# Gated linear attention and a channel mix on 8 cores: the order of the gate products and of two scalings of Wo

## The chip, the cores and the metric

One Trainium2 chip, 8 cores, one batch row of the input on each core. The same program runs on all of them, and they share nothing. The time is the device time in microseconds of the slowest core. The kernel before takes 1440.0 us (median of 3 runs, 1439.02 to 1440.31).

## The reference

For each batch row, x is 4096 tokens of 1024 features. The layer is a gated linear attention with 4 heads (key width 256, value width 512), then a layer norm on the sum with x; then a channel mix, and again a layer norm on the sum.

```
q, k = heads(x @ Wq) * 256**-0.5, heads(x @ Wk)
v = heads(x @ Wv)
gk = heads(log_sigmoid(x @ gk_w1 @ gk_w2 + gk_b2) / 16)
S_t = S_{t-1} * exp(gk_t)[:, None] + k_t[:, None] * v_t[None, :]
o_t = q_t @ S_t
o = o * rsqrt(mean(o*o) + 1e-5) * g_norm_w * silu(x @ Wg)
x1 = layernorm(x + o @ Wo)
xr, xk = mu_r*x1 + (1-mu_r)*x1_prev, mu_k*x1 + (1-mu_k)*x1_prev
out = layernorm(x1 + sigmoid(xr @ W_r) * (relu(xk @ W_k)**2 @ W_v))
```

## The kernel before, in words

The 4096 tokens are 16 tiles of 256 (numbered 0 to 15), each of two chunks of 128. The kernel has two stages. In the first the attention runs tile by tile, and its gated output goes to memory. Tile 15 is the seam: its scan is interleaved with the first products by Wo. In the second stage the output product, the two norms and the channel mix run tile by tile.

Each engine has a program of its own, written out by hand in its order; the engines wait for each other on semaphores only. So the order in which a block's code stands is the order in which that engine does it, and an instruction that waits holds up all behind it on its engine.

In the loop over tiles 1 to 14 each tile i has eight slots n, one for each chunk and head. In a slot TensorE does two blocks of the next tile's projections (V in slots 0 to 3, keys in 4 and 5, queries in 6 and 7), then the scan of this tile's head n (`scan_out`, L559: one product of values and masked scores, L567, and two of state and queries, L573), its two state products (`scan_state`, L587), and one G block of the next head (`g_unit`, whose products stand at L513 as those of V do). The scores of a chunk (L555) stand between the two blocks of slots 0 and 4.

The decay's logits of the next tile are made by `gate_product` (L503), four parts of two products 128x256, each into one bank of 512 columns. In the kernel before two parts stand ahead of the first V block of slot 0 and two ahead of the second. ScalarE empties each with an Exp (`u_part`, L838), then takes the Ln of each half of the result (`ln_part`, L845); it copies V blocks (`v_out`, L866), squares the scan's output with a sum (`square_o`, L883) and applies Silu to the G block (`silu`, L873). Exp and Ln are served by one loaded table and Silu by another; copy and square are done under either. The table loads are not in the code; the compiler puts them in front of the activation that needs one.

All parts, V, G, key and query blocks take their PSUM bank from one ring of four (`Ring`, `P.take`): the take number m gets the bank of take m-4 and waits until that one has been emptied. A tile takes 28 banks. The scan's output has a bank of its own, so that each `scan_out` waits for the DVE's `gate` (L1146) of the head before.

The DVE does the mask of the scores (L1107), the state update (L1129), the gate (L1146), the cast of the state (L1138), the cumulated decays of the next tile (L1064, in slots 1 and 2) and the key and query scalings. Wo is multiplied by the norm's weight in place, in eight pieces: seven on the DVE (`scale_wo`, L1154) and one on ScalarE. `scale_wo(n, r)` is the piece r of column half n. In tile 15 TensorE does one quarter of a Wo product (`output_part`, L597) in every slot; in slot 2 the first of column half 1 waits for `scale_wo(1, 2)`:

```
if n == 2:
    t.wait_ge(*at("vwo", 1, 2))
    t.wait_ge(*at("awo", 3))
```

Of the kernel before, what the change touches and what calls it, by code (L numbers as in the profile page):

```python
# [20 lines left out]
class Table:  # L21
# [12 lines left out]
    def did(self, name, *key):  # L34
        self.count[name] += 1
        self.value[(name,) + key] = self.count[name]
        return self.handle[name], 1
# [6 lines left out]
    def at(self, name, *key):  # L44
        if not self.known:
            return self.handle[name], 1
        return self.handle[name], self.value[(name,) + key]
# [42 lines left out]
def build(tb_, known):  # L90
# [25 lines left out]
    with ExitStack() as ES:  # L116
# [81 lines left out]
        def bank(n, a=0, b=512):  # L198
            return PS[:, n * 512 + a:n * 512 + b]
# [8 lines left out]
        did, landed, at, place = tb_.did, tb_.landed, tb_.at, tb_.place  # L208
        block = ES.enter_context(nc.Block())

        def decays(i):
            return (F1b, F2b) if i == 1 else (F1, F2)

        def slots(i):

            if i == 0:
                return [(0, 0), (0, 1), (1, 0), (0, 2), (1, 1), (0, 3), (1, 2), (1, 3)]
            return [(c, h) for c in range(2) for h in range(4)]
# [254 lines left out]
        def _(t):  # L473
            P = Ring([0, 1, 2, 3])
# [18 lines left out]
            def gate_product(i, p, b, before):  # L493
                place["gk", i, p] = b
                if p == 0:
                    t.wait_ge(*at("vz", i))
                    if i == 0:
                        t.wait_ge(*at("vb", 5))
                if before:
                    t.wait_ge(*at(*before))  # L500
                for e in range(2):
                    m = 2 * p + e
                    mm = t.matmul(bank(b, e * 256, e * 256 + 256), GW2[:, m * 128:(m + 1) * 128], ZB[:, :],  # L503
                                  start=True, stop=True)
                mm.then_inc(*did("pgk", i, p))
# [99 lines left out]
            for n in range(4):  # L605
                b, before = P.take(("av", n // 2, n % 2, 0))
                place["v", n // 2, n % 2, 0] = b
                banks.append(b)
            for tile in range(2):
                for kp in range(4):  # L610
# [4 lines left out]
                    for c in range(2):  # L615
                        n = 2 * tile + c
# [59 lines left out]
            P, O = P2, O2  # L676
# [22 lines left out]
            P = Ring(order)  # L699
# [4 lines left out]
            for i in range(1, NT - 1):  # L704
                nxt = i + 1
                for n, (c, h) in enumerate(slots(i)):
                    if n == 0:
                        for p in range(2):
                            b, before = P.take(("au", nxt, p))
                            gate_product(nxt, p, b, before)  # L710
                    if n < 4:
                        v_unit(nxt, n // 2, 2 * (n % 2))
                    elif n < 6:
                        k_unit(nxt, 2 * (n - 4))
                    else:
                        q_unit(nxt, 2 * (n - 6))
                    if h == 0:
                        scores(i, c)
                    if n == 0:
                        for p in range(2, 4):  # L720
                            b, before = P.take(("au", nxt, p))
                            gate_product(nxt, p, b, before)
                    if n < 4:
                        v_unit(nxt, n // 2, 2 * (n % 2) + 1)
                    elif n < 6:
                        k_unit(nxt, 2 * (n - 4) + 1)
                    else:
                        q_unit(nxt, 2 * (n - 6) + 1)
                    scan_out(i, c, h)
                    scan_state(i, c, h)  # L730
                    if n == 5 and i + 2 < NT:
                        z_product(i + 2)
                    if n < 7:
                        g_unit(i, *slots(i)[n + 1])
                    else:
                        g_unit(nxt, 0, 0)

            freed = dict(zip(P.banks, P.freed))
            P = Ring([0, 1])
# [90 lines left out]
        def _(a):  # L830
            def u_part(i, p):
                Fa, _ = decays(i)
                a.wait_ge(*at("pgk", i, p))
                if p == 0 and i >= 2:
                    a.wait_ge(*at("vk", i - 1, 3))
                if p == 0 and i == 2:
                    a.wait_ge(*at("vk", 0, 3))
                a.activation(Fa[:, p * 512:(p + 1) * 512], bank(place.get(("gk", i, p), 0)), AF.Exp,  # L838
                             scale=-1.0).then_inc(*did("au", i, p))

            def ln_part(i, q):
                Fa, _ = decays(i)
                if q == 0:
                    a.wait_ge(*at("au", i, 3))
                a.activation(Fa[:, q * 1024:(q + 1) * 1024], Fa[:, q * 1024:(q + 1) * 1024], AF.Ln,  # L845
                             bias=1.0).then_inc(*did("aln", i, q))

# [74 lines left out]
            for i in range(1, NT - 1):  # L922
                nxt = i + 1
                for n, (c, h) in enumerate(slots(i)):
                    if n == 0:
                        u_part(nxt, 0)
                        u_part(nxt, 1)
                    if n < 4:
                        v_out(nxt, n // 2, 2 * (n % 2))
                    if n == 0:  # L930
                        u_part(nxt, 2)
                        u_part(nxt, 3)
                    if n < 4:
                        v_out(nxt, n // 2, 2 * (n % 2) + 1)
                    square_o(i, c, h)
                    if n == 0:
                        ln_part(nxt, 0)
                        ln_part(nxt, 1)
                    if n == 3:
                        exps(nxt)  # L940
                    if n < 7:
                        silu(i, *slots(i)[n + 1])
                    else:
                        silu(nxt, 0, 0)
# [72 lines left out]
            n = 2 * LAST + 1  # L1017
# [12 lines left out]
        def _(v):  # L1030
# [118 lines left out]
            def scale_wo(n, r):  # L1149

                if r == 0:
                    v.wait_ge(*at("wo%d" % n, 0))
                ap = WO[:, n * 8192:(n + 1) * 8192].rearrange("p (q r f) -> p q r f", q=4, r=4)[:, :, r, :]
                v.tensor_scalar(ap, ap, gnw[r], None, ALU.mult).then_inc(*did("vwo", n, r))  # L1154
# [25 lines left out]
            for i in range(1, NT - 1):  # L1180
                nxt = i + 1
# [90 lines left out]
            for n, (c, h) in enumerate(slots(LAST)):  # L1272
                if n < 2:
                    mask(LAST, n)
                state(LAST, c, h)
                if n == 7:
                    residual(0, 1)
                gate(LAST, c, h)
                state_cast(LAST, c, h)
                if n < 2:  # L1280
                    scale_wo(1, 1 + n)
                if n == 3:
                    residual(0, 0)
                if n == 6:
                    y_norm(0, 0)
# [19 lines left out]
            n = 2 * LAST + 1  # L1305
            b = place.get(("f", LAST, 1), 0)
# [85 lines left out]
```

## Time and profile before

| what | value |
|---|---|
| median of the runs (3) | 1440.0 us |
| the profiled execution | 1440.9 us |
| its span, slowest core (core 6) | 1439.0 us |
| spans of the eight cores | 1434.8 us (core 0) to 1439.0 us |
| TensorE busy | 1401.1 us, 97% |
| VectorE (DVE) busy | 873.5 us, 61% |
| ScalarE (ACT) busy | 618.0 us, 43% |
| GpSimd (POOL) busy | 234.5 us, 16% |
| mean granted TensorE clock of each core | 0.995 to 0.997 |

The span runs from the first to the last instruction of a core; the execution's time has some 2 us more around it. The busy share of TensorE is an average over the whole program: the few places in which it stands still are found in the rows in order of time.

The order of the costliest groups on the profile's page, as far as they meet the change: the scan's state update on the DVE (744 ns each), the gate on the DVE (750 ns), Silu and square on ScalarE (597 and 596 ns), the V copy (586 ns).

### The profile page before, as it was taken

The numbers are of one execution on the slowest core, as the hardware profiler recorded it, in microseconds if no ns is written. First come the engines' busy times: TensorE is split into PE (matmuls) and PEld (weight loads), VectorE is DVE, ScalarE is ACT, GpSimd is POOL, SyncE is SP. The second block draws the span as 40 slices with busy tenths as digits, with TensorE's granted clock in tenths as the row PEclk, the third lists the DMA queues.
The fourth block names the chain that finished last, engine by engine and source line by source line (L and its number), as shares of the span: only waits on it lengthen the run. The fifth ranks groups of instructions, "written<-read, shape, count | busy, mean of one in ns | idle before, by whom it ended". The sixth has DMA issues, their size and how long they took to land.

```text
span 1439.0 us, 25786 instructions; the slowest of 8 cores (1434.8 to 1439.0 us)
## 1 busy us (share of the span) xinstructions
PE 1401.1 (97%) x8320; PEld 789.3 (55%) x8320; DVE 873.5 (61%) x1432; ACT 618.0 (43%) x978; POOL 234.5 (16%) x649
## 2 busy tenths in 40 slices
PE   5999999999999999999999999999999999999996
PEld 2655565565565565566556554555555555555553
DVE  2476676667666666667667674655555555565554
ACT  2536446455455554554644623333333333333332
POOL 2011111111111111111111112222222122222211
PEclk9999999999999999999999999999999999999998
DMA  9972133234134134144112198254555445444411
GB/s 148 172 125 45 45 67 69 43 67 74 37 67 82 30 67 81 31 67 82 38 31 52 47 240 250 64 116 121 101 129 115 110 106 106 105 103 103 103 45 59
DMA packets 157831, 127.39 MB, mean 89 GB/s; under 512 B 135235, under 2 KB 135491, under 8 KB 154374
## 3 DMA queue, kind: packets, MB, share of 16 engines
q1 hardware_dynamic: 151798, 94.16, 27.4%
q0 software_dynamic: 5904, 31.59, 13.9%
q8 instruction: 71, 1.16, 0.3%
q14 instruction: 58, 0.48, 0.1%
HBM read 90.73 MB, written 44.04 MB: 94 GB/s over the span
## 4 chain that ended last, share of the span: by engine, by line
PE 95%; DMA 2%; issue 1%; DVE 1%; ACT 1%; POOL 0%; DVEq 0%; ACTq 0%; POOLq 0%
PE PS L513 30%; PE PS L533 16%; PE PS L597 15%; PE PS L787 8%; PE PS L800 8%; PE PS L813 7%; PE PS L573 4%; PE PS L587 4%; PE PS L567 2%; DMA WV<-wv 2%; PE PS L503 1%; PE PS L555 1%; PE PS L489 0%; DVE U L1129 0%; ACT F L853 0%
## 5 line engine op out<-in xcount | busy, mean ns | idle before, releaser
L1129 DVE SCALAR_TENSOR_TENSOR U<-U,EAC,PS 128x512 f32<-128x512 f32 x240 | 168.6, 744 | 127.1 <-PE PS L587 127.1
L513 PE MATMUL PS<-WG,XB 128*128 128x512 bf16 x1024 | 241.7, 379 | 0.0
L513 PE MATMUL PS<-WV,XB 128*128 128x512 bf16 x992 | 227.9, 381 | 3.2 <-DMA WV<-wv 1.3
L597 PE MATMUL PS<-WO,OT 128*128 128x512 bf16 x1024 | 225.7, 380 | 2.4 <-DVE WO L1154 2.4
L597 PEld LDWEIGHTS PS<-WO,OT 128*128 128x128 bf16 x1024 | 100.2, 98 | 123.7 <-issue 3.9
L513 PEld LDWEIGHTS PS<-WG,XB 128*128 128x128 bf16 x1024 | 99.1, 98 | 119.8 <-issue 3.0
L513 PEld LDWEIGHTS PS<-WV,XB 128*128 128x128 bf16 x992 | 96.3, 98 | 117.4 <-issue 8.6
L883 ACT ACTIVATE OG<-PS 128x512 bf16<-128x512 f32 x128 | 76.3, 596 | 169.4 <-PE PS L573 162.4
L403 POOL TENSOR_SCALAR MSQ<-SSQ 128x1 f32<-128x1 f32 x128 | 24.4, 190 | 745.5 <-ACT OG L883 745.4
L873 ACT ACTIVATE GR<-PS 128x512 bf16<-128x512 f32 x128 | 76.3, 597 | 138.0 <-PE PS L513 135.5
L1146 DVE SCALAR_TENSOR_TENSOR OG<-PS,RSD,GR 128x512 bf16<-128x512 f32 x128 | 96.0, 750 | 59.3 <-POOL RSD L406 56.8
L533 PE MATMUL PS<-XB,WK 128*128 128x256 bf16 x1024 | 118.8, 273 | 0.7 <-ACT V L866 0.7
L533 PE MATMUL PS<-XB,WQ 128*128 128x256 bf16 x1024 | 117.2, 273 | 0.0
L787 PE MATMUL PS<-XK,WKK 128*128 128x256 bf16 x1024 | 114.4, 273 | 0.0
L866 ACT CAST V<-PS 128x512 bf16<-128x512 f32 x128 | 74.4, 586 | 91.3 <-PE PS L513 89.1
L800 PE MATMUL PS<-WR,XR 128*128 128x512 bf16 x512 | 113.1, 379 | 0.0
L813 PE MATMUL PS<-WF,HH 128*128 128x512 bf16 x512 | 113.1, 379 | 0.0
L533 PEld LDWEIGHTS PS<-XB,WQ 128*128 128x128 bf16 x1024 | 100.1, 98 | 17.7
L533 PEld LDWEIGHTS PS<-XB,WK 128*128 128x128 bf16 x1024 | 99.5, 98 | 18.4 <-issue 1.1
L787 PEld LDWEIGHTS PS<-XK,WKK 128*128 128x128 bf16 x1024 | 100.1, 98 | 15.1 <-issue 0.4
L1138 DVE TENSOR_SCALAR SB<-U,EAC 128x512 bf16<-128x512 f32 x248 | 107.7, 476 | 0.0
L998 ACT ACTIVATE RS<-XY 128x1024 f32<-128x1024 f32 x31 | 32.8, 1057 | 158.6 <-DVE XY L1262 139.1
(108 smaller groups left out, 1587.3 us busy)
## 6 DMA issues: line engine op xcount, KB each, us to landing
og<-OG SPq DMA_DIRECT2D x64, 256.0 KB, 2.8
XY<-x SPq DMA_DIRECT2D x16, 1024.0 KB, 6.2
out<-XY SPq DMA_DIRECT2D x31, 512.0 KB, 3.3
XB<-xt POOLq DMA_DIRECT2D x16, 512.0 KB, 5.9
WG<-wg POOLq DMA_DIRECT2D x4, 1024.0 KB, 71.8
wobf<-wo POOLq DMA_DIRECT2D x4, 1024.0 KB, 10.8
WO<-wobf SPq DMA_DIRECT2D x2, 2048.0 KB, 13.6
WV<-wv POOLq DMA_DIRECT2D x3, 1024.0 KB, 28.8
```

What stands on the lines that cost most here:

```text
L513: mm = t.matmul(bank(b), XB[i % 3][:, k * 256 + c * 128:k * 256 + c * 128 + 128], W[:, g * 4096 + k * 512:g * 4096 + (k + 1) * 512], start ...
L533: mm = t.matmul(bank(b, e * 256, e * 256 + 256), W[:, m * 1024 + k * 128:m * 1024 + (k + 1) * 128], XB[i % 3][:, k * 256:(k + 1) * 256], s ...
L597: mm = t.matmul(PS[:, b * 512 + n * 512:b * 512 + (n + 1) * 512], OT[j % 2][:, k * 256 + c * 128:k * 256 + c * 128 + 128], WO[:, n * 8192 ...
L787: mm = t.matmul(PS[:, b * 512 + e * 256:b * 512 + (e + 1) * 256], WKK[:, m * 1024 + k * 128:m * 1024 + (k + 1) * 128], XK[j % 2][:, k * 25 ...
L800: mm = t.matmul(PS[:, b * 512 + n * 512:b * 512 + (n + 1) * 512], XR[j % 2][:, k * 256 + c * 128:k * 256 + c * 128 + 128], WR[:, n * 4096 ...
L813: mm = t.matmul(PS[:, b * 512 + n * 512:b * 512 + (n + 1) * 512], HH[j % 2][:, k * 256 + c * 128:k * 256 + c * 128 + 128], WF[:, n * 4096 ...
L866: a.copy(V[i % 2][:, c * 2048 + g * 512:c * 2048 + (g + 1) * 512], bank(place.get(("v", i, c, g), 0))).then_inc(*did("av", i, c, g))
L873: a.activation(gr(i, c, h), bank(place.get(("g", i, c, h), 0)), AF.Silu).then_inc(*did("ag", i, c, h))
L883: a.activation(og(i, c, h), bank(place.get(("o", i, c, h), 0)), AF.Square, accum_out=SSQ[:, k:k + 1]).then_inc(*did("asq", i, c, h))
L1129: v.scalar_tensor_tensor(us, us, EAC[pi % 3][:, m * 2 + pc:m * 2 + pc + 1], bank(DB[e]), ALU.mult, ALU.add).then_inc(*did("vst", i, c, h, e))
L1138: v.tensor_scalar(SB[:, m * 512:(m + 1) * 512], U[:, m * 512:(m + 1) * 512], EAC[i % 3][:, m * 2 + c:m * 2 + c + 1], None, ALU.mult).then_ ...
L1146: v.scalar_tensor_tensor(og(i, c, h), bank(place.get(("o", i, c, h), 0)), RSD[:, k:k + 1], gr(i, c, h), ALU.mult, ALU.mult).then_inc(*did( ...
```

## The change

Two things are moved; no instruction that computes is added or taken away.

In tiles 1 to 14 the four gate parts of the next tile no longer stand two and two ahead of the two V blocks of slot 0. One stands ahead of each of the first four V blocks, in slots 0 and 1. ScalarE's Exp of a part moves along, and the Ln of each half stands in the slot in which the half's two parts are made. In tile 15 the DVE does its two pieces of Wo's second column half (pieces 1 and 2) both in slot 0, where it did one in slot 0 and one in slot 1.

```diff
 # TensorE
-                    if n == 0:
-                        for p in range(2):
-                            b, before = P.take(("au", nxt, p))
-                            gate_product(nxt, p, b, before)
+                    if n < 2:
+                        b, before = P.take(("au", nxt, 2 * n))
+                        gate_product(nxt, 2 * n, b, before)
                     if n < 4:
                         v_unit(nxt, n // 2, 2 * (n % 2))
...
                     if h == 0:
                         scores(i, c)
-                    if n == 0:
-                        for p in range(2, 4):
-                            b, before = P.take(("au", nxt, p))
-                            gate_product(nxt, p, b, before)
+                    if n < 2:
+                        b, before = P.take(("au", nxt, 2 * n + 1))
+                        gate_product(nxt, 2 * n + 1, b, before)
                     if n < 4:
                         v_unit(nxt, n // 2, 2 * (n % 2) + 1)
 # ScalarE
-                if q == 0:
-                    a.wait_ge(*at("au", i, 3))
+                a.wait_ge(*at("au", i, 2 * q + 1))
...
-                    if n == 0:
-                        u_part(nxt, 0)
-                        u_part(nxt, 1)
+                    if n < 2:
+                        u_part(nxt, 2 * n)
                     if n < 4:
                         v_out(nxt, n // 2, 2 * (n % 2))
-                    if n == 0:
-                        u_part(nxt, 2)
-                        u_part(nxt, 3)
+                    if n < 2:
+                        u_part(nxt, 2 * n + 1)
                     if n < 4:
                         v_out(nxt, n // 2, 2 * (n % 2) + 1)
                     square_o(i, c, h)
-                    if n == 0:
-                        ln_part(nxt, 0)
-                        ln_part(nxt, 1)
+                    if n < 2:
+                        ln_part(nxt, n)
 # DVE, tile 15
-                if n < 2:
-                    scale_wo(1, 1 + n)
+                if n == 0:
+                    scale_wo(1, 1)
+                    scale_wo(1, 2)
```

TensorE in slots 0 and 1 of tile 1 in the kernel before (PS is any PSUM bank, ZB and GW_69 are the gate product's operands, WV and WG the V and G weights, XB the tile's x; the rows with V, PM, SB and KT are scan and state):

```order
L503 MATMUL PS<-ZB,GW_69 128x256 x4
L513 MATMUL PS<-WV,XB_61 128x512 x8
L555 MATMUL PS<-QF_56,KF_57 128x128 x8
L503 MATMUL PS<-ZB,GW_69 128x256 x4
L513 MATMUL PS<-WV,XB_61 128x512 x8
L567 MATMUL PS<-V_52,PM_66 128x512
L573 MATMUL PS<-SB,QF_56 128x512 x2
L587 MATMUL PS<-V_52,KT_58 128x512 x2
L513 MATMUL PS<-WG,XB_60 128x512 x8
L513 MATMUL PS<-WV,XB_61 128x512 x16
```

The same place on TensorE in the changed kernel:

```order
L503 MATMUL PS<-ZB,GW_69 128x256 x2
L513 MATMUL PS<-WV,XB_61 128x512 x8
L555 MATMUL PS<-QF_56,KF_57 128x128 x8
L503 MATMUL PS<-ZB,GW_69 128x256 x2
L513 MATMUL PS<-WV,XB_61 128x512 x8
L567 MATMUL PS<-V_52,PM_66 128x512
L573 MATMUL PS<-SB,QF_56 128x512 x2
L587 MATMUL PS<-V_52,KT_58 128x512 x2
L513 MATMUL PS<-WG,XB_60 128x512 x8
L503 MATMUL PS<-ZB,GW_69 128x256 x2
L513 MATMUL PS<-WV,XB_61 128x512 x8
L503 MATMUL PS<-ZB,GW_69 128x256 x2
```

Two gate parts have moved behind the first G block, one ahead of each V block of slot 1.

ScalarE in slots 0 and 1 of tile 1 in the kernel before (L838 is the Exp of a part, L866 the V copy, L883 the square, L845 the Ln, L873 the Silu):

```order
L838 ACTIVATE F_48<-PS 128x512 x2
L866 CAST V_51<-PS 128x512
L838 ACTIVATE F_48<-PS 128x512 x2
L866 CAST V_51<-PS 128x512
L883 ACTIVATE OG_64,SSQ<-PS 128x512
L845 ACTIVATE F_48<-F_48 128x1024 x2
L873 ACTIVATE GR<-PS 128x512
L866 CAST V_51<-PS 128x512 x2
L883 ACTIVATE OG_64,SSQ<-PS 128x512
L873 ACTIVATE GR<-PS 128x512
```

The same place on ScalarE in the changed kernel, whose lines are numbered a little lower (L836 Exp, L863 copy, L880 square, L842 Ln, L870 Silu):

```order
L836 ACTIVATE F_48<-PS 128x512
L863 CAST V_51<-PS 128x512
L836 ACTIVATE F_48<-PS 128x512
L863 CAST V_51<-PS 128x512
L880 ACTIVATE OG_64,SSQ<-PS 128x512
L842 ACTIVATE F_48<-F_48 128x1024
L870 ACTIVATE GR<-PS 128x512
L836 ACTIVATE F_48<-PS 128x512
L863 CAST V_51<-PS 128x512
L836 ACTIVATE F_48<-PS 128x512
L863 CAST V_51<-PS 128x512
L880 ACTIVATE OG_64,SSQ<-PS 128x512
```

Between two Silu there now stand Exp and Ln in slot 0 and again in slot 1, where they stood in slot 0 alone.

The DVE in slots 0 to 2 of tile 15 in the kernel before (L1107 is the mask, L1129 the state, L1146 the gate, L1138 the cast, L1154 a scaling of Wo):

```order
L1107 TENSOR_TENSOR PM_66<-PS,MASK 128x512
L1129 SCALAR_TENSOR_TENSOR U<-U,EAC_76,PS 128x512 x2
L1146 SCALAR_TENSOR_TENSOR OG_63<-PS,RSD,GR 128x512
L1138 TENSOR_SCALAR SB<-U,EAC_74 128x512 x2
L1154 TENSOR_SCALAR WO<-WO,COLS 128x4x512
L1107 TENSOR_TENSOR PM_67<-PS,MASK 128x512
L1129 SCALAR_TENSOR_TENSOR U<-U,EAC_76,PS 128x512 x2
L1146 SCALAR_TENSOR_TENSOR OG_63<-PS,RSD,GR 128x512
L1138 TENSOR_SCALAR SB<-U,EAC_74 128x512 x2
L1154 TENSOR_SCALAR WO<-WO,COLS 128x4x512
L1129 SCALAR_TENSOR_TENSOR U<-U,EAC_76,PS 128x512 x2
```

The same place on the DVE in the changed kernel (L1148 is the scaling, L1101 the mask, L1123 the state, L1140 the gate, L1132 the cast):

```order
L1101 TENSOR_TENSOR PM_66<-PS,MASK 128x512
L1123 SCALAR_TENSOR_TENSOR U<-U,EAC_76,PS 128x512 x2
L1140 SCALAR_TENSOR_TENSOR OG_63<-PS,RSD,GR 128x512
L1132 TENSOR_SCALAR SB<-U,EAC_74 128x512 x2
L1148 TENSOR_SCALAR WO<-WO,COLS 128x4x512 x2
L1101 TENSOR_TENSOR PM_67<-PS,MASK 128x512
L1123 SCALAR_TENSOR_TENSOR U<-U,EAC_76,PS 128x512 x2
L1140 SCALAR_TENSOR_TENSOR OG_63<-PS,RSD,GR 128x512
L1132 TENSOR_SCALAR SB<-U,EAC_74 128x512 x2
L1123 SCALAR_TENSOR_TENSOR U<-U,EAC_76,PS 128x512 x2
```

The second scaling has moved ahead of the mask, the state, the gate and the casts of the second head.

## Rows read from the trace of the kernel before

**Rows 1.** The page: the chain that ended last, by engine.

```profile
PE 95%; DMA 2%; issue 1%; DVE 1%; ACT 1%; POOL 0%; DVEq 0%; ACTq 0%; POOLq 0%
```

**Rows 2.** TensorE in order of time, tile 5: start, duration, operation, count.

```profile
318.11 0.60 PE L503 MATMUL PS<-ZB,GW 128*128 128x256 bf16 x4
...
320.28 0.61 PE L555 MATMUL PS<-QF,KF 128*128 128x128 bf16 x8
320.72 0.73 PE L503 MATMUL PS<-ZB,GW 128*128 128x256 bf16 x4
321.57 1.89 PE L513 MATMUL PS<-WV,XB 128*128 128x512 bf16 x8
...
323.94 0.59 PE L587 MATMUL PS<-V,KT 128*128 128x512 bf16 x2
324.37 1.89 PE L513 MATMUL PS<-WG,XB 128*128 128x512 bf16 x8
326.10 3.62 PE L513 MATMUL PS<-WV,XB 128*128 128x512 bf16 x16
```

**Rows 3.** ScalarE in order of time, tiles 4 and 5.

```profile
273.93 1.28 ACT L873 ACT_TABLE_LOAD   x1
275.22 0.60 ACT L873 ACTIVATE GR<-PS 128x512 bf16<-128x512 f32 x1
...
319.04 1.28 ACT L838 ACT_TABLE_LOAD   x1
320.34 1.09 ACT L838 ACTIVATE F<-PS 128x512 f32<-128x512 f32 x2
...
324.78 1.05 ACT L845 ACTIVATE F<-F 128x1024 f32<-128x1024 f32 x1
```

**Rows 4.** TensorE in order of time, tiles 1 and 4.

```profile
106.18 0.60 PE L503 MATMUL PS<-ZB,GW 128*128 128x256 bf16 x4
107.23 1.89 PE L513 MATMUL PS<-WV,XB 128*128 128x512 bf16 x8 [0.46 <-ACT GR L873]
...
267.58 0.38 PE L503 MATMUL PS<-ZB,GW 128*128 128x256 bf16 x2
...
268.70 1.89 PE L513 MATMUL PS<-WV,XB 128*128 128x512 bf16 x8
```

**Rows 5.** TensorE in order of time, tile 15; in brackets idle time and its releaser.

```profile
854.23 0.38 PE L567 MATMUL PS<-V,PM 128*128 128x512 bf16 x1 [0.57 <-DVE OG L1146]
...
855.30 1.89 PE L513 MATMUL PS<-WG,XB 128*128 128x512 bf16 x8
859.59 2.81 PE L597 MATMUL PS<-WO,OT 128*128 128x512 bf16 x8 [2.40 <-DVE WO L1154]
...
864.08 1.89 PE L513 MATMUL PS<-WG,XB 128*128 128x512 bf16 x8
```

**Rows 6.** The DVE in order of time, tile 15.

```profile
853.11 0.75 DVE L1146 SCALAR_TENSOR_TENSOR OG<-PS,RSD,GR 128x512 bf16<-128x512 f32 x1 [0.20 <-POOL RSD L406]
...
854.57 0.74 DVE L1154 TENSOR_SCALAR WO<-WO,COLS 128x2048 bf16<-128x2048 bf16 x1
855.23 0.68 DVE L1107 TENSOR_TENSOR PM<-PS,MASK 128x512 bf16<-128x512 f32 x1
...
857.15 0.74 DVE L1146 SCALAR_TENSOR_TENSOR OG<-PS,RSD,GR 128x512 bf16<-128x512 f32 x1
...
858.60 0.74 DVE L1154 TENSOR_SCALAR WO<-WO,COLS 128x2048 bf16<-128x2048 bf16 x1
```

**Rows 7.** Stretches: length, busy per engine, granted clock, DMA share, GB/s.

```profile
318.00:324.00 6.00, 5.89 (x38) 3.01 (x36) 2.23 (x4) 4.89 (x8) 0.01 (x1) 1.00 0.13 46
...
859.50:864.10 4.60, 4.51 (x14) 1.75 (x15) 0.00 (x0) 0.32 (x1) 0.00 (x0) 0.63 0.96 260
```

**Rows 8.** Core 0, TensorE in order of time, tile 15.

```profile
857.12 1.89 PE L597 MATMUL PS<-WO,OT 128*128 128x512 bf16 x8 [2.40 <-DVE WO L1154]
...
859.92 1.89 PE L513 MATMUL PS<-WG,XB 128*128 128x512 bf16 x8
```

## The prediction

> **What bounds the kernel now.** I first read the chain of work that ended last: TensorE holds 95% of it [rows 1], so only time in which TensorE stands still, or runs at a lower clock, can be won or lost. Then I read TensorE's own rows in order of time through one tile of the attention stage, adding start to start, because a wait of a few tenths is in no list of waits. Eight products of 128x512 take 1.73 us (326.10 - 324.37) [rows 2]. The first gate group and the V block behind it take 320.28 - 318.11 = 2.17 us, so the four gate products take 0.44. The second gate group starts at 320.72, and the V block behind it not at 321.16 but at 321.57 [rows 2]: TensorE stood still for 0.41 us. ScalarE's rows say why: it ends the Silu of the tile's first head, loads a table (319.04, 1.28 us), and only at 320.34 starts the two Exp that empty the first two gate banks, done at 321.43 [rows 3]. In a ring of four banks the V block needs the second of these. Other tiles: in tile 1 the wait stands ahead of the first V block, 107.23 - 106.18 - 0.44 = 0.61 us; in tile 4 it is 268.70 - 267.58 - 0.44 = 0.68 [rows 4]; in the other twelve it is the 0.41 of rows 2.
>
> The third view is TensorE in tile 15. The Wo product at 859.59 waited 2.40 us for the DVE's scaling, and the head before it 0.57 us for a gate [rows 5]. What starts at 859.59 also runs slowly: from there to the G block at 864.08 are 4.49 us [rows 5], at a granted clock of 0.63 [rows 7], a mean of mostly the 1.2 GHz level and some of the 2.4 GHz one. Core 0 has the same wait of 2.40 us without the slow piece: the same rows take 859.92 - 857.12 = 2.80 us there [rows 8]. So the slow clock behind the wait costs this core 1.69 us.
>
> **Part 1, the gate parts in front of four V blocks.** No product, Exp, Ln or V copy is added or taken; each is moved. TensorE: with one gate part (0.22 us) ahead of each block, the offsets from the tile's first gate product are: block V0 0.22, scores 1.95, part 1 2.39, V1 2.61, scan of head 0 4.34, its state products 4.99 (323.94 is 0.65 behind the scan's place in rows 2, 321.57 + 1.72), G1 5.42 (0.43 more, 324.37 - 323.94), part 2 7.15, V2 7.37, part 3 9.10, V3 9.32.
>
> The ring of four now goes part 0, V0, part 1, V1, G1, part 2, V2, part 3, V3. Each needs the bank of the fourth before it. V0, part 1 and V1 need banks emptied before or by the first Silu (over at 0.93, as 319.04 - 318.11). G1 at 5.42 needs the Exp of part 0 (over near 2.83, as its start 320.34 is at 2.23 and it takes 0.60): free. Part 2 needs the copy of V0, V2 the Exp of part 1, part 3 the copy of V1, all of which stand ahead of the first Ln on ScalarE, at 5.8 as below: free. V3 needs the Silu of G1, and that is the only near one. ScalarE does it behind a longer row than it needs: square of head 0, Ln of the first half, table load, Silu. In the rows the Ln starts 324.78 - 323.94 = 0.84 us behind the state products [rows 2, 3], so at 4.99 + 0.84 = 5.83. One Ln is 1.05, the load 1.28, the Silu 0.60, with some 0.05 between them: over at 8.81, and seen by TensorE 0.14 later (321.43 to 321.57), at 8.95. V3 wants it at 9.32. It is covered by 0.37 us, the thinnest cover of this change. The stall in front of V1 goes: the Exp of part 1 is wanted only by V2. Gain: 0.61 + 0.68 + 12 x 0.41 = 6.21 us.
>
> What is added: the second pair of Exp now comes after a Silu, so each of 14 tiles has two more table loads, 2 x 1.28 x 14 = 36 us of ScalarE. Block 1 on ScalarE becomes load, Exp, copy, Exp, copy, square, Ln, load, Silu of the third G block. Counted on from 8.81: load to 10.1, Exp, copy, Exp to 11.7, copy to 12.25, square and its read to 13.0, Ln to 13.9, load to 15.2, Silu to 15.8. TensorE wants that Silu's bank only four takes on, near 20, and the DVE's gate of that head near 20 as well. The square of head 1 starts near 12.2 instead of on its products' end near 12.0; the next head's scan, which needs the gate made from it, is at 17.3. The Ln's two halves are wanted by the DVE's cumulations behind gates 1 and 2, near 15 and 20; they are there at 6.9 and 13.9. The added wait of each Ln is for ScalarE's own Exp, older than the square between them. All this I price at nothing. The bounds are 0 and, for V3, one more load in the row (1.28 us less 0.37) a tile; I take 0, because every duration in the row was measured in this very order of work.
>
> The Trainium skill speaks against this part: ScalarE: Activation LUTs, "What ACT_TABLE_LOAD costs" and "Table sets: the hidden batching unit", say to group activations by table set, as each switch is a load of about 1.28 us and a drain of about 1.38 more. The trace agrees on the load and shows no drain: in rows 3 the load ends at 320.32 and the Exp starts at 320.34, and behind the load of 273.93, over at 275.21, the Silu starts at 275.22. By the page's sum of 2.66 us a switch V3 would stall; what a switch of twice the load would do is worked out as a rival below.
>
> **Part 2, both Wo scalings in the first head of tile 15.** The DVE now does them at 854.57 and 855.23, the second over near 855.97. Mask 1, state and gate of head 1 and their casts, which follow, move 0.66 us (855.23 - 854.57) later; the scaling at 858.60 is gone [rows 6]. TensorE ends its G block at 855.30 + 1.73 = 857.03 and the Wo product can start at once: 859.59 - 857.03 = 2.56 us won. Next it wants the gate of head 1. That stood at 857.15 [rows 6] and is now at 857.81, over at 858.56. The same step before took from 853.11 + 0.75 to 854.23 on TensorE, 0.37 us [rows 5, 6], so the scan starts at 858.93 instead of 857.03 + 1.73 = 858.76. A new wait of 0.17. It leaves 2.39. With waits of 0.57 and 0.17 in place of 0.57 and 2.40, I expect the clock to stay up: the 0.41 us waits of twelve tiles have not lowered it in this core (the stretch around one is granted 1.00) [rows 7]. That gives 1.69 more. Sum 4.08. Bounds: 2.39 if the clock falls all the same, and less if the gate of head 1 came later still. SP's stores and weight loads move with these heads; the first product of the second stage waits for a chain that starts at TensorE's own last product of tile 15, so it moves along. I price that at nothing.
>
> **Sum.** 6.21 + 4.08 = 10.3 us. The profiled execution took 1440.9 us (span 1439.0, 1.9 around it), which gives 1430.6. The median of the runs is 1440.0, 0.9 below that execution, so I forecast 1429.7 us. Core 0 wins only 8.6, but it was 4.2 us ahead.
>
> **Rivals.**
> The silu row is longer than I count, by 0.7 us a tile: V3 stalls 0.3 in 14 tiles, 4.2 us come back, 1433.9 us. For it speaks the thin cover of 0.37, and tile 4, where the wait was 0.27 longer than in its neighbours. Against it, the same instructions in rows 3 show no slack in which more could hide. Chance 0.12.
> The clock falls in tile 15 all the same: 1.69 less, 1431.4 us. Core 0 against core 6 shows that it isn't bound to the wait alone. 0.07.
> Part 2 moves its wait to the gate: if the DVE's head 1 ended with the Wo scaling's old end, the 4.1 us stay: 1433.8 us. Against it, the DVE rows are all back to back and the removed scaling was the last. 0.03.
> Slower: a table switch costs twice the load in the new order. Place: V3 of each tile. The first switch would push Exp, copy, Exp, copy past the products' end, 0.47 us late at the square, and the second would add 1.28, 1.75 in all; less the cover of 0.37 V3 stalls 1.38 us, 14 times 19.3, less the gain of 10.3: 9.0 slower, 1449.0 us. It decides for slower once the row is more than 0.37 + 10.3/14 = 1.11 us longer. Against it, 15 to 20 ns between load and activation in rows 3. 0.03.
> The change doesn't do what it says, because V1 waits for something else as late (the copy of V0, the mask): no change in part 1 and none in the clock, 1437.6. 0.03; half of it I count as no change.
>
> **How the numbers follow.** The forecast has 0.72; 0.12, 0.07, 0.03, 0.03 and 0.03 go to the rivals. The measurement can tell about 0.2% (2.9 us) from no change. Faster: 0.72 + 0.12 + 0.07 + 0.03 and a part of the last, less a little for what I have not thought of, 0.94; same 0.02; slower 0.04. Range: the forecast's own is 1428 to 1431.5, from the 1.3 us between the runs of before and 1.69 of the clock. It reaches up to 1434.5 to take in the stall at V3 and the lost part 2, and down to 1427.5.
>
> **What would show it.** Each tile of the first stage 0.41 us shorter (0.61 in tile 1). The gate products in four pairs, each followed at 0.22 us by its V block. The Silu of G1 over some 0.5 us ahead of V3. 28 more table loads, each of 1.28 us. In tile 15 the Wo product straight behind the G block and a small wait for the gate ahead of the next scan, with the following G block 4.1 us earlier and the granted clock at 1.00. I am wrong if V3 starts late behind ScalarE, if the low clock shows up elsewhere in tile 15, or if the second stage begins with a wait.

## The result and the profile after

The changed kernel takes 1432.73 us (median; 1431.6 at the lowest), against 1440.0 before: the ratio is 0.9956, with a 95% interval of 0.9944 to 0.9967. That is 7.3 us faster where 10.3 were forecast, and inside the range, in the part above 1431.5 us that was added for a stall at V3. Four of the six executions compared lie between 1431.6 and 1432.7 us, two at 1435.28 and 1436.08. Runs in which one die of the chip was clocked down as a whole are left out of this comparison and of the others; in the first set of experiments that held for one die in all runs, so only the stretches of cores 0 to 3 are read there.

The page of the changed kernel: the busy line, and the chain of work that ended last (they answer to the table before and to [rows 1]).

```profile
PE 1397.8 (98%) x8320; PEld 789.7 (55%) x8320; DVE 873.7 (61%) x1432; ACT 651.1 (46%) x1006; POOL 234.6 (16%) x649
...
PE 96%; DMA 2%; issue 1%; DVE 0%; ACT 0%; POOL 0%; DVEq 0%; POOLq 0%; ACTq 0%
```

TensorE's chain holds 96% now. ScalarE is busy for 33 us more and has 28 instructions more: the table loads, two in each of 14 tiles, which cost nobody anything by their mere number.

Because TensorE is the chain, a core's span can be cut at three of TensorE's starts: tile 1's first gate product, tile 15's first Wo product, and the second stage's first product by WKK. The slowest core before is core 6, after it is core 5.

| stretch, us | before, core 6 | after, core 5 | difference |
|---|---|---|---|
| up to tile 1's first gate product | 106.18 | 105.67 | -0.51 |
| attention tiles, to the first Wo product | 742.33 | 738.53 | -3.80 |
| seam, to the first product by WKK | 50.46 | 46.37 | -4.09 |
| second stage to the end | 540.03 | 540.03 | 0 |
| span | 1439.0 | 1430.6 | -8.4 |

The seam gives 4.09 us, forecast 4.08. The attention tiles give 3.80, forecast 6.21. The remaining 0.5 us is the start, which scatters from core to core by 3 us with the first loads. All eight cores agree on the attention tiles to 0.15 us, in both kernels.

TensorE in order of time in the changed kernel, slots 0 and 1 of tile 5 on core 5 (start, duration, operation, count; it answers to [rows 2]):

```profile
316.17 0.38 PE L503 MATMUL PS<-ZB,GW 128*128 128x256 bf16 x2
316.39 1.89 PE L513 MATMUL PS<-WV,XB 128*128 128x512 bf16 x8
...
318.56 0.38 PE L503 MATMUL PS<-ZB,GW 128*128 128x256 bf16 x2
318.78 1.89 PE L513 MATMUL PS<-WV,XB 128*128 128x512 bf16 x8
...
323.31 0.38 PE L503 MATMUL PS<-ZB,GW 128*128 128x256 bf16 x2
323.53 1.89 PE L513 MATMUL PS<-WV,XB 128*128 128x512 bf16 x8
325.26 0.38 PE L503 MATMUL PS<-ZB,GW 128*128 128x256 bf16 x2
325.65 1.89 PE L513 MATMUL PS<-WV,XB 128*128 128x512 bf16 x8
```

Three of the four V blocks start 0.22 us behind their gate pair: no wait. The second, V1, is the one that stood 0.41 us late before; that wait is gone. The fourth, V3, starts 0.39 us behind its pair: a new wait of 0.17 us. No list of waits shows it. ScalarE's rows of the same stretch do (they answer to [rows 3]; the bracket holds idle time and what ended it):

```profile
322.00 1.05 ACT L842 ACTIVATE F<-F 128x1024 f32<-128x1024 f32 x1
323.61 1.28 ACT L870 ACT_TABLE_LOAD   x1 [0.56 <-PE PS L513]
324.90 0.60 ACT L870 ACTIVATE GR<-PS 128x512 bf16<-128x512 f32 x1
325.52 1.28 ACT L836 ACT_TABLE_LOAD   x1
```

The Ln is over at 323.05. The load of Silu's table does not start then, but only at 323.61, 0.56 us later, and what ended the idle time is the G product of this very Silu. The load stands behind the Silu's wait. So the Silu is over at 325.50, and V3, which takes the bank it empties, starts at 325.65.

TensorE and the DVE in tile 15 of the changed kernel, core 5 (they answer to [rows 5, 6]), in two views:

```profile
849.92 0.38 PE L567 MATMUL PS<-V,PM 128*128 128x512 bf16 x1 [0.57 <-DVE OG L1140]
...
850.99 1.89 PE L513 MATMUL PS<-WG,XB 128*128 128x512 bf16 x8
852.72 1.89 PE L597 MATMUL PS<-WO,OT 128*128 128x512 bf16 x8
854.60 0.38 PE L567 MATMUL PS<-V,PM 128*128 128x512 bf16 x1
...
855.68 1.89 PE L513 MATMUL PS<-WG,XB 128*128 128x512 bf16 x8
```

```profile
850.26 1.41 DVE L1148 TENSOR_SCALAR WO<-WO,COLS 128x2048 bf16<-128x2048 bf16 x2
...
853.50 0.74 DVE L1140 SCALAR_TENSOR_TENSOR OG<-PS,RSD,GR 128x512 bf16<-128x512 f32 x1
```

The Wo product starts 1.73 us behind the G block, without a wait. The scan behind it comes at 854.60 where 852.72 + 1.73 = 854.45 was possible: the forecast wait for the DVE's gate, 0.15 us (0.17 forecast). From one G block to the next are 855.68 - 850.99 = 4.69 us, where [rows 5] have 8.78. The stretch of busy times and granted clock there (it answers to [rows 7]):

```profile
855.00:860.00 5.00, 5.00 (x25) 2.25 (x24) 2.98 (x6) 1.28 (x3) 0.74 (x2) 1.00 0.91 288
```

The granted clock stays at 1.00 through the seam, on all eight cores.

### The profile page after: what moved, and what is told of

Read it like the earlier page. It is cut to its first block, busy times and chain, and to the rows that moved or that the text cites. A ratio compares the mean times of both kernels' runs of the same rounds, so it can differ in the third digit from the quotient of the medians.

```text
span 1430.6 us, 25830 instructions; the slowest of 8 cores (1427.8 to 1430.6 us)
## 1 busy us (share of the span) xinstructions
PE 1397.8 (98%) x8320; PEld 789.7 (55%) x8320; DVE 873.7 (61%) x1432; ACT 651.1 (46%) x1006; POOL 234.6 (16%) x649
## 4 chain that ended last, share of the span: by engine, by line
PE 96%; DMA 2%; issue 1%; DVE 0%; ACT 0%; POOL 0%; DVEq 0%; POOLq 0%; ACTq 0%
PE PS L513 30%; PE PS L533 16%; PE PS L597 15%; PE PS L785 8%; PE PS L798 8%; PE PS L811 7%; PE PS L573 4%; PE PS L587 4%; PE PS L567 2%; DMA WV<-wv 2%; PE PS L555 1%; PE PS L503 1%; PE PS L489 0%; ACT F L850 0%; ACT F L854 0%
## 5 line engine op out<-in xcount | busy, mean ns | idle before, releaser
L1123 DVE SCALAR_TENSOR_TENSOR U<-U,EAC,PS 128x512 f32<-128x512 f32 x240 | 168.6, 744 | 115.7 <-PE PS L587 115.7
L880 ACT ACTIVATE OG<-PS 128x512 bf16<-128x512 f32 x128 | 77.0, 602 | 165.6 <-PE PS L573 159.6
L1140 DVE SCALAR_TENSOR_TENSOR OG<-PS,RSD,GR 128x512 bf16<-128x512 f32 x128 | 96.0, 750 | 66.4 <-POOL RSD L406 65.6
L870 ACT ACTIVATE GR<-PS 128x512 bf16<-128x512 f32 x128 | 76.3, 597 | 115.5 <-PE PS L513 115.1
L1132 DVE TENSOR_SCALAR SB<-U,EAC 128x512 bf16<-128x512 f32 x248 | 107.7, 476 | 0.0
L863 ACT CAST V<-PS 128x512 bf16<-128x512 f32 x128 | 74.6, 587 | 66.9 <-PE PS L513 64.8
```

The source lines that it names most:

```text
L863: a.copy(V[i % 2][:, c * 2048 + g * 512:c * 2048 + (g + 1) * 512], bank(place.get(("v", i, c, g), 0))).then_inc(*did("av", i, c, g))
L870: a.activation(gr(i, c, h), bank(place.get(("g", i, c, h), 0)), AF.Silu).then_inc(*did("ag", i, c, h))
L880: a.activation(og(i, c, h), bank(place.get(("o", i, c, h), 0)), AF.Square, accum_out=SSQ[:, k:k + 1]).then_inc(*did("asq", i, c, h))
L1123: v.scalar_tensor_tensor(us, us, EAC[pi % 3][:, m * 2 + pc:m * 2 + pc + 1], bank(DB[e]), ALU.mult, ALU.add).then_inc(*did("vst", i, c, h, e))
L1132: v.tensor_scalar(SB[:, m * 512:(m + 1) * 512], U[:, m * 512:(m + 1) * 512], EAC[i % 3][:, m * 2 + c:m * 2 + c + 1], None, ALU.mult).then_ ...
L1140: v.scalar_tensor_tensor(og(i, c, h), bank(place.get(("o", i, c, h), 0)), RSD[:, k:k + 1], gr(i, c, h), ALU.mult, ALU.mult).then_inc(*did( ...
```

## The experiments

Three things were to be settled. Which part brings what. Whether the 0.17 us at V3 is theory A (the table load stands behind the Silu's wait for G1, and V3 takes that bank) or one of its rivals: a gate pair costs that much whatever the bank, or the row of square, Ln, load and Silu is too long by itself. And, once the second set of runs showed it, why the seam's gain varies. The experiments ran in three sets, each with the kernel before timed beside them.

### Each part alone

`gates_only` and `gates_alone_2` are the changed kernel with this put back:

```diff
-                if n == 0:
-                    scale_wo(1, 1)
-                    scale_wo(1, 2)
+                if n < 2:
+                    scale_wo(1, 1 + n)
```

`wo_only` and `wo_alone_2` are the kernel before with the opposite edit. What was expected of the first pair of runs, and of its repeat:

> Part 1 alone: the gate parts one by one, tile 15 as before. Theory A (a late table load takes back 0.17 us a tile at the fourth V block): the stretch from tile 1's first gate product to tile 15's first Wo product is 742.3 - 3.8 = 738.5 us on every core, and the seam from that Wo product to the first product of the second stage stays 50.5 us on a core whose clock falls and 48.8 on one whose clock doesn't; the time is 3.8 us under the kernel before, 1436.2 against 1440. The prediction's own term was 6.2 us. Rival B (part 1 gives nothing by itself, the whole gain is the seam): 0.

> Part 2 alone. Both theories: attention tiles as before (742.3 us), the wait of 2.40 us in tile 15 gone, a new one of some 0.15 us for the gate of head 1, seam 46.4 us on all cores, with the granted clock at 1.00. That is 4.1 us less on the cores whose clock fell before (seven of eight), so 1435.9 against 1440. If the clock fell for another reason than the 2.40 us wait, it falls again: 2.4 us less only.

> Part 1 alone, timed anew. Attention tiles 738.6 us, seam 50.5 us where the clock falls and 48.8 where not, as before: 3.8 us under the kernel before.

> Part 2 alone, timed anew. Attention tiles 742.3 us; seam 46.4 us with nothing given back (4.1 us under the kernel before), and by theory E up to some 3.4 us given back on cores whose transposes and stores land late beside the load of WF: 1 to 4 us under the kernel before.

Part 1 alone: the attention tiles take 738.54 to 738.65 us on cores 0 to 3 of the first run and 738.54 to 738.82 on seven cores of the second; the timed comparison gives 1436.65 against 1440.27 us, 0.9974 (0.996 to 0.9987), so 3.6 us of the expected 3.8. Its seam keeps the wait of 2.4 us and is 48.8 us long on five cores of the twelve read and 50.4 to 50.7 on six. The twelfth, core 4 of the second run, took 52.2 and lost 3 us ahead of the first Wo product too: TensorE waited 2.79 us there for a transposed piece of the gated output (OT) to land, and its clock fell behind this wait and once more behind the one for the Wo scaling.

Part 2 alone: the tiles take 742.3 us as before on all but two cores (742.5 and 742.6), and the seam 46.4 us on four of the eight cores of the second run, as expected. It takes up to 47.6 on the others, and up to 48.8 in the first run. The timed comparison gives 1437.07 against 1440.27 us, 0.9977 (0.9965 to 0.9989): 3.2 of 4.1 us. Each part alone changes its own stretch as it does in the changed kernel, so the two are independent, and 2.4 of the 3.0 us by which the forecast was missed belong to part 1.

### The fourth V block

`part3_behind` gives V3 another bank. Gate part 3 is taken and done behind V3, and its Exp behind V3's copy; V3 then takes the bank of V1:

```diff
-                    if n < 2:
-                        b, before = P.take(("au", nxt, 2 * n + 1))
-                        gate_product(nxt, 2 * n + 1, b, before)
+                    if n == 0:
+                        b, before = P.take(("au", nxt, 1))
+                        gate_product(nxt, 1, b, before)
                     if n < 4:
                         v_unit(nxt, n // 2, 2 * (n % 2) + 1)
...
+                    if n == 1:
+                        b, before = P.take(("au", nxt, 3))
+                        gate_product(nxt, 3, b, before)
...
```

> The changed kernel with gate part 3 behind the fourth V block instead of ahead of it, so that this V block takes the bank of the second V block, and part 3 the bank of G1, 1.7 us later. Theory A (the fourth V block waits for the Silu of G1, whose table load starts only when G1's product is done): the wait of 0.17 us goes in all 14 tiles, a tile is 52.46 us instead of 52.63, and the time 2.4 us under the changed kernel, 10.3 under the kernel before: 1429.7. Rival C (0.17 us is the cost of a gate pair in front of a V block, whatever the bank): a tile stays 52.63 and the time 7.9 us under the kernel before.

`early_load` leaves the order and moves the table load out from behind the wait, by a Silu of one column whose result nothing uses. Its input is a column of constants, for whose load ScalarE waits once, ahead of its first V copies:

```diff
+            a.wait_ge(*at("cst", 0))
...
                     if n < 2:
                         ln_part(nxt, n)
+                        a.activation(ST[:, 30:31], COLS[:, 0:1], AF.Silu)
```

> The changed kernel with one more Silu of one column (its result is used by nothing) directly behind each Ln in slots 0 and 1, which waits for nothing, so that the table is loaded there and not behind the wait for the G block. Theory A (the load stands behind the wait for G1's product, 0.56 us of idle time ahead of it): the load starts within 0.05 us of the Ln's end, the Silu of G1 is over some 0.3 us earlier, and of the fourth V block's wait of 0.17 us at most 0.03 is left: 2.0 to 2.4 us under the changed kernel. Rival D (the row of square, Ln, load and Silu is itself too long, or the Ln's added wait holds it up): the wait stays 0.17 or grows by the 0.2 us of the added Silu, to 0.4: 0 to 3 us over the changed kernel.

The attention tiles take 736.19 to 736.26 us in both, on cores 0 to 3: 2.3 us under the changed kernel, 6.13 under the kernel before. ScalarE in order of time with the early load, core 1, tile 2:

```profile
163.00 1.05 ACT L842 ACTIVATE F<-F 128x1024 f32<-128x1024 f32 x1
164.06 1.28 ACT L934 ACT_TABLE_LOAD   x1
165.36 0.20 ACT L934 ACTIVATE ST<-COLS 128x1 f32<-128x1 f32 x1
165.47 0.58 ACT L870 ACTIVATE GR<-PS 128x512 bf16<-128x512 f32 x1
```

TensorE in the same place:

```profile
166.25 0.38 PE L503 MATMUL PS<-ZB,GW 128*128 128x256 bf16 x2
166.47 1.89 PE L513 MATMUL PS<-WV,XB 128*128 128x512 bf16 x8
```

The load starts as the Ln ends, 0.56 us of idle time are gone, the Silu is over at 166.05, 8.88 us from the tile's first gate product (157.17) where it was 9.33, and V3 stands 0.22 us behind its pair. That settles it against both rivals: with the gate pair left in front of V3, and with ScalarE's row longer by a Silu, the wait is gone. What held V3 was where the load stood.

### What a table switch costs

`two_more_loads` puts a Silu and an Exp of one column behind the Ln of slot 0 alone, three loads in a row in place of one:

```diff
+            a.wait_ge(*at("cst", 0))
...
                         ln_part(nxt, n)
+                    if n == 0:
+                        a.activation(ST[:, 30:31], COLS[:, 0:1], AF.Silu)
+                        a.activation(ST[:, 22:23], COLS[:, 0:1], AF.Exp)
```

> The changed kernel with a Silu and then an Exp of one column (used by nothing) behind the Ln of slot 0, so that two more table loads stand in the row ahead of the Silu of G1: three in place of one. If a switch costs its load of 1.28 us alone, the Silu is over at 6.9 + 3 x 1.30 + 2 x 0.2 + 0.6 = 11.8 us from the tile's first gate product, the fourth V block starts at 11.9 instead of 9.48, and a tile is 2.4 us longer, 34 us over the changed kernel in 14 tiles (more if the clock falls behind the wait). If each switch also cost a drain of its own length, the Silu would be 3 x 1.3 us later still: 6.3 us a tile, 88 us in all.

There is one run of it, 1478.94 us. ScalarE in order of time, core 1, tile 2:

```profile
168.71 1.28 ACT L935 ACT_TABLE_LOAD   x1
170.00 0.20 ACT L935 ACTIVATE ST<-COLS 128x1 f32<-128x1 f32 x1
170.21 1.28 ACT L936 ACT_TABLE_LOAD   x1
171.51 0.20 ACT L936 ACTIVATE ST<-COLS 128x1 f32<-128x1 f32 x1
171.72 1.28 ACT L870 ACT_TABLE_LOAD   x1
173.01 0.60 ACT L870 ACTIVATE GR<-PS 128x512 bf16<-128x512 f32 x1
```

TensorE there:

```profile
173.75 1.46 PE L513 MATMUL PS<-WV,XB 128*128 128x512 bf16 x6 [2.47 <-ACT GR L870]
```

Each load is 1.28 us and the next instruction starts 0.01 to 0.02 us behind it. From the tile's first gate product at 161.81, the Silu is over 11.8 us and V3 starts 11.94 us later, both as expected from the load alone. The tiles grow by 39.5 us on the least hit cores, 2 and 6 (778.1), not 34. The other 5 us are the clock. On core 6 eleven of the 14 tiles have no fall of it and are 2.46 us longer than in the changed kernel (55.09 against 52.63), 34.4 us in 14 tiles, as expected from the load alone. In the other three the same wait of 2.47 us is followed by a low clock, and each costs 1.69 us more, 5.1 together. Busy times and granted clock behind that wait on core 6, in tile 3, without a fall, and in tile 4, with one:

```profile
227.40:235.40 8.00, 7.96 (x37) 3.62 (x38) 4.28 (x5) 7.13 (x11) 1.30 (x3) 1.00 0.21 19
282.50:290.50 8.00, 7.97 (x30) 3.30 (x31) 3.50 (x5) 6.32 (x10) 1.30 (x3) 0.79 0.09 9
```

The other cores have three to five such tiles. This is the slower rival's mechanism made by hand, with its place and its kind of price.

The Trainium skill (ScalarE: Activation LUTs, "What ACT_TABLE_LOAD costs") counts 1.28 us of load and a drain of 1.38 for each switch. The load agrees with these rows; with the drains the tiles would have grown by some 88 us (an estimate from its figures), and they grew by 39.5, of which 34.4 are not the clock's.

### What the seam gives back

In the second set the changed kernel won less: 1435.67 against 1441.36 us, 0.996 (0.9947 to 0.9973), 5.7 us.

> The changed kernel beside the versions of this call. Attention tiles 738.5 us, seam 46.4 us on a core without a wait for the mixed input, time 7.9 us under the kernel before by the sum of the stretches.

> The changed kernel with gate part 3 behind the fourth V block, timed again beside it. Attention tiles 736.2 us; the time 2.3 to 2.4 us under the changed kernel and 10.2 under the kernel before, 1429.8 against 1440, if the seam gives nothing back. If the seam's input chain takes part of it back (theory E: the earlier tile 15 comes, the closer its transposes lie to the load of WF), a core shows a seam over 46.4 us with a wait for XK, and up to 2 us are lost.

> As the kernel with part 3 behind, and SP issues the 2 MB load of WF behind the two transposes of tile 0's normed rows, not ahead of the first. Theory E: the first transpose lands some 3 us after its issue instead of 10 to 14, the second in 3.0 us on every core, and no core waits for XK in the seam: 46.4 us on all; the time as with part 3 behind or up to 2 us less where that waited. WF lands some 12 us after its issue, 2 to 3 us ahead of its first use. Rival F (the transposes are slow by themselves or by the other load, WR): landing times stay as they are, and the product with WF may wait, 0 to 5 us slower.

The tiles were 738.5 and 736.2 us as they should be, but for two cores (740.1 and 736.8) that waited for the first OT to land. The seams were not. With the changed kernel four cores had 46.4 to 46.5, the others up to 49.84; with part 3 behind, one of eight had 46.4 and the largest was 51.18. Its 2.4 us shrank to 2.0: 1433.65 us, 0.9945 (0.9932 to 0.9958). The DVE in order of time in the changed kernel on core 0 of that run:

```profile
887.34 1.23 DVE L1229 TENSOR_TENSOR DF<-YT 128x2048 bf16<-128x2048 bf16 x1 [5.79 <-DMA YT<-YB]
888.67 3.26 DVE L1235 SCALAR_TENSOR_TENSOR XK<-DF,COLS,YT 128x256 bf16<-128x256 bf16 x8
```

TensorE there, and the granted clock behind it, in two views:

```profile
892.18 8.00 PE L785 MATMUL PS<-XK,WKK 128*128 128x256 bf16 x47 [3.41 <-DVE XK L1235]
```

```profile
892.00:900.00 8.00, 7.82 (x47) 5.90 (x48) 4.25 (x10) 2.04 (x3) 1.59 (x6) 0.64 0.21 79
```

The normed rows of tile 0 go through a transpose by DMA (YT), and the DVE mixes them into the input of the second stage's first product. On this core the second transpose landed 6.5 us after its issue; on cores without a wait for XK it takes 3.0 to 3.2. TensorE waited 3.41 us for it. Its clock was low behind that wait (0.64 over the 8 us from 892), so that the second stage took 542.72 us instead of 540.0: 2.7 us lost once more, behind a wait that the forecast priced at nothing.

What is on the DMA queues by then is in SP's rows, the same core (the duration is how long SP was busy issuing):

```profile
864.53 0.33 SPq L339 DMA_DIRECT2D WF<-wfbf  x1
869.65 0.34 SPq L276 DMA_DIRECT2D og<-OG  x1
870.44 8.30 SPq L298 DMA_TRANSPOSE YT<-YB  x1
878.83 0.54 SPq L276 DMA_DIRECT2D og<-OG  x1
```

The load of WF, 2 MB for a product some 40 us away, is issued 6 us ahead of the first transpose, whose issue then takes SP 8.3 us. This set has a second kind of wait. With part 3 behind, on core 5, ScalarE's square of the last head but one waited 2.5 us for an earlier store of the gated output to land, and the last scan came 1.62 us late behind its gate. `behind_wf_later` moves the load of WF behind the transposes:

```diff
-                    s.wait_ge(*at("pg", LAST, 1, 1))
-                    s.wait_ge(*at("cv", 9))
-                    s.dma_start(out=WF[:, :], in_=wfbf_d[:, :]).then_inc(*landed("wf", 0))
...
             transpose_y(0, (1,))
+            s.wait_ge(*at("pg", LAST, 1, 1))
+            s.wait_ge(*at("cv", 9))
+            s.dma_start(out=WF[:, :], in_=wfbf_d[:, :]).then_inc(*landed("wf", 0))
```

SP's rows with it, on its slowest core, core 3:

```profile
870.09 1.61 SPq L298 DMA_TRANSPOSE YT<-YB  x1
...
881.17 1.22 SPq L298 DMA_TRANSPOSE YT<-YB  x1
882.54 0.45 SPq L347 DMA_DIRECT2D WF<-wfbf  x1
```

The issue takes 1.6 us. Over the eight cores the first transpose's issue takes 1.2 to 3.1 us and it lands 3.0 to 7.9 us after it began, where the same kernel with the early load of WF had 5.3 to 10.1 and 11.3 to 14.7. The time is 1431.2 us against 1433.65 without the move and 1441.36 before, 0.9928 (0.9915 to 0.9941). The largest seam is 48.39 us. The wait for XK stood on seven cores without the move (0.7 to 3.3 us) and stands on one with it (0.5). The late last gate is not cured: six cores had it without the move (up to 1.6 us), four with it (up to 1.8). So of the expected 46.4 us on all cores, four had it, and what delays the stores behind that gate stays open. So does why the same changed kernel had seams of 46.9 us at most in its first profile and of up to 49.8 here.

The last two runs take this move with and without part 3 moved, in the third set:

> The changed kernel with one move: SP issues the load of WF behind the two transposes of tile 0's normed rows. Theory E (part of the seam's 4.1 us is given back to transposes and stores that land late beside WF): attention tiles 738.5 us as in the changed kernel, the largest seam of a core 48.5 us at most where the changed kernel had 49.8, and the time 1 to 2.5 us under the changed kernel's 1435.7 against 1441.4, that is 7 to 8 us under the kernel before. Rival (the gain of the version with WF later was chance or came from part 3): as the changed kernel, 5.7 us under the kernel before.

> Part 3 behind the fourth V block and WF later, timed anew beside the version without part 3 moved: 736.2 us in the attention tiles, 2.3 us less than that version, and 10 us under the kernel before. If the seam's waits grow with the earlier start, less than 2.3.

The changed kernel with WF later takes 1432.25 against 1440.27 us, 0.9946 (0.9933 to 0.9958), with seams of 46.4 us on seven cores and 47.2 on one. With part 3 behind as well it takes 1430.65 us, 0.9932 (0.992 to 0.9945), with 46.4 on seven and 47.9 on one, tiles of 736.2. The step between them is 1.6 us of the expected 2.3. With both moves the kernel is 9.6 and 10.2 us under the kernel before, in two comparisons, where the changed kernel has 7.3 and 5.7; in the set that holds both it takes 1431.2 us against 1435.67. WF's move alone has 8.0, at the upper end of the expected 7 to 8 and over the rival's 5.7; how much of that over 7.3 or 5.7 is the move and how much the set stays open, as the plain changed kernel wasn't in the last one.

## Why the forecast was right, and where it was not

The direction came out, the waits that were to go went, and the size is within the range, but only in the part that was added for rivals: the forecast's own 1428 to 1431.5 us missed. Point by point:

- V1's wait goes, because it waited for the Exp of part 1: right. V1 stands 0.22 us behind its pair in all tiles. With V3's wait taken away the tiles give 6.13 us, of the 6.21 read from [rows 2, 4].
- "I take 0" for V3: wrong, and this is the step that failed. The row behind it has the Silu over at 8.81 us from the tile's first gate product, with the load placed straight behind the Ln. It is over at 325.50 - 316.17 = 9.33, as the load waits for G1's product, until 323.61. With the 0.15 us to TensorE V3 starts at 9.48, against the wanted 9.32. The cover was not 0.37 but -0.16 to -0.17, times 14 tiles: 2.3 to 2.4 us of the 3.0 by which the forecast was too low. In the kernel before the load behind the Ln has no idle time only because the G product was done there (in tile 5 it starts at 324.37 [rows 2], the load at 326.79): "measured in this very order of work" was true of the durations and not of the waits. The first rival had the place and nearly the size (a row longer by 0.7 us; it was 0.52), without the cause, at a chance of 0.12.
- Two more loads a tile cost nothing by themselves: right, 33 us more of ScalarE's time are seen in no other place.
- Against the Trainium skill's rule of grouping by table set (ScalarE: Activation LUTs, "Table sets: the hidden batching unit"): right here, as part 1 alone wins 3.8 us in the tiles. But the rule was not idle: what took back over a third of part 1 is a switch, though by its place and not by a drain.
- The 2.40 us in tile 15, the new wait of 0.17 for the gate and the clock: right, 4.09 for 4.08. That the low clock hung on that wait is shown by part 1 alone, whose seams are 48.8 or 50.4 to 50.7 while the seams without this wait or a later one are 46.4. Core 0 against core 6 in [rows 5, 8] gave its price. It also showed that it comes on some cores and not on others; after the same wait it fell on seven cores of eight before, and in part 1 alone on three of the four cores read and on four of eight.
- "It moves along, I price that at nothing" for the start of the second stage: right in the profiled execution, where seams are 46.4 and 46.9 at most, and wrong as a rule. The chain moves with TensorE, but it shares SP with loads: WF's, shown above by moving it, and perhaps those of WKK and WR, which wasn't tried. In the second set it cost the changed kernel up to 3.5 us of a core's seam and 2.7 more by the clock.
- The sum: 1440.9 - 3.80 - 4.09 and 0.5 for an earlier start gives the 1432.48 of the profiled execution to 0.1. Beside V3, the median is off by 0.6 us: it lies 0.25 above the profiled execution, where the forecast kept the 0.9 by which the kernel before's lay below its own, and the earlier start gave 0.5 back.

The other rivals: the clock did not fall in tile 15, part 2's wait did not go over to the gate, and no slower case came.

Where a table load stands could have been read before. In the kernel before, ahead of tile 1, ScalarE was idle for 5.03 us, and the load of Silu's table began only then, with a G product as what ended the idle time:

```profile
80.25 1.28 ACT L873 ACT_TABLE_LOAD   x1 [5.03 <-PE PS L513]
```

## What to carry to other kernels

A table load that the compiler puts in front of an activation stands behind that activation's semaphore wait, so on a path that counts it begins only when the input is there; a tiny activation of the next table, with no wait, put behind the last one of the old table lets it load earlier (here the Silu was over 0.45 us sooner). When a block is moved in front of another in a ring of banks, write out the ring anew and look whose bank each take gets: here one swap of two takes was worth 2.3 us. And when a wait is removed from the tensor engine, look for large loads that are issued just ahead of short transfers on its path.

## What the runs showed of the hardware that I had not expected

- With a 2 MB load issued 6 us ahead of a DMA transpose, SP spent 5.3 to 10.1 us on issuing the transpose (1.2 to 3.1 us with the load behind it), and it landed after 11 to 15 us instead of 3 to 8.
- After a wait of 2.40 us the granted clock fell on some cores and not on others, in one and the same execution, at a price of 1.69 us; after one of 2.47 us that came in each of 14 tiles of a core it fell in three. After one of 3.41 us it fell and cost 2.7, and after one of 3.33 us (core 4, part 3 behind, second set) it did not. In the attention tiles and the seam no wait of 1.93 us or less was followed by a low clock on the cores read.
- In the rows of several cores the first product of a V block is missing from the records, which reads as an extra 0.2 us behind a gate pair; the count (x7 for x8) and the next start tell it apart from a wait.
